# A fifth gather buffer in the first attention pass: the normalised node rows are parked in DRAM meanwhile

## The chip, the cores and the metric

One NeuronCore of a Trainium2 chip runs the whole program. The metric is device time in microseconds for one execution. TensorE multiplies matrices, VectorE and ScalarE work on rows, GpSimd issues the indirect gathers and scatters here, SyncE (SP) issues the plain transfers; 16 DMA engines move the data.

## The reference, cut to what matters

Four layers work on a graph of 3125 nodes with 256 features and 100,000 edges sorted by target. Each layer adds a graph part and a mixing part, both on the normalised rows, to the node features x, and then an expert or feed-forward part. The first layer's graph part is an attention over edges:

```
xn = layernorm(x)
Q, K, V = xn @ Wq, xn @ Wk, xn @ Wv               # 8 heads of 32
s = sum over a head of Q[dst] * K[src] * 32**-0.5
m = max over the edges of a target of s, and 0
w = exp(s - m[dst])
out = (sum over a target of V[src] * w) / (sum of w + 1e-8)
out = layernorm(xn + (out @ Wo + bo))
out = layernorm(out + gelu(out @ w1 + b1) @ w2 + b2)
x = x + out + mixing(xn)
```

The rows xn are needed twice: for Q, K, V and the mixing ahead of the attention, and as the residual behind it.

## The kernel before, in words

The 3125 rows are 25 tiles of 125. The node features stay in SBUF as X, [128, 25, 256] in float32, over the whole program. During the first layer the normalised rows are held as A, of the same size, made by `DenseStart` beside the first sort of edges. `DenseStart` also writes the keys and values of each node as one row of 512 floats (2 KB) to the DRAM table `a_table`, and the queries to `a_queries`.

`sort_edges` runs twice, for the main edges (name `em`) and for those of the first expert part (name `eg`). In each, SP loads key and tile rows per group of 8 columns of edges, at most three groups ahead (L340 to L356), VectorE and TensorE find each edge's slot, and GpSimd scatters the edges, 8 scatters per group (L414 to L420). GpSimd has its own list of groups and follows at its own pace. Beside the second sort runs `DenseMix`: it adds the mixing part to X tile by tile (reading A on TensorE, 25 tiles), and at group 33 SP parks X in the DRAM tensor `a_parked` (L2201 to L2207), so that X's room is free in the attention.

`edge_rows` then reads the sorted slots back (`net_mr_data`), loads the queries into Q behind them (`load_queries`, L1978), and makes the masks.

`edge_pass` is the attention over edges. The edges stand in 125 groups of 8 slots x 125 rows. Per group GpSimd issues 8 indirect gathers, each with 128 rows of 2 KB from `a_table`, into one of RING buffers (L591 to L601). Group g waits before its first gather until `slot_summed` says that TensorE has summed group g - RING. Then, per group g:
- VectorE `score` (L758 to L790) waits for the gathers, multiplies the keys in place with the queries, sums them per head, and takes the top;
- ScalarE takes exp; VectorE `send` (L792 to L806) multiplies the values in place with the weights, one turn of the loop later, behind `score` of the next group;
- TensorE `sum_slots` (L642 to L650) adds the 8 slots in PSUM and frees the buffer; later `total` and VectorE's `scale` and `add` bring the group into `acc`.

Each block of BLOCK = 4 groups has further work: two scans over the running maxima and what follows them (`scan`, `fall_behind`, `lower`) on VectorE. The order of the instructions of every engine is written out by the loops over i at the end of each engine's block; nothing is scheduled by a planner.

The ring in this pass is three buffers of its own (`ae_rows`) and one in X's room (`more=[spare]`, the first 16 of X's 25 tiles, seen as 8 slots of 512 floats). Other small tensors of the pass are lent tiles 16 to 24 of X. Every gather into the X room is shown as `net_X` in the trace.

Behind the pass, `finish_heads` divides on VectorE; beside it, SP issues X's return (`take_back`, L1982). `turn_rows` transposes the result. `project` loads the weights of Wo and multiplies; VectorE adds bias and A (L1461, L1463). SP waits for X's return inside `project` (`wait_back`). Stages are blocks with a barrier of all engines at the end, so a stage ends when its last engine, SP included, is through its list.

`shares` splits a transfer of 125 partitions into two, of 112 and of 13.

Of the kernel before, what the change touches and what calls it, by code (L numbers as in the profile page):

```python
# [5 lines left out]
F32 = mybir.dt.float32  # L6
# [6 lines left out]
N = 3125  # L13
NP = 125
T = N // NP
D = 256
# [3 lines left out]
class Scope:  # L20
# [5 lines left out]
    def __init__(self, nc, name):  # L26
        self.nc, self.name, self.stack, self.mine = nc, name, ExitStack(), []
# [69 lines left out]
def shares(to, of):  # L97


    parts = to.shape[0]  # L100
    if parts <= WIDE or parts == 128:
        return [(to, of)]
    return [(to[0:WIDE], of[0:WIDE]), (to[WIDE:parts], of[WIDE:parts])]
# [1104 lines left out]
def flat(ap):  # L1208
    return ap.rearrange("p a b -> p (a b)")
# [156 lines left out]
def turn_rows(nc, rows, turned, const, name, halves=2, send=None):  # L1366


    with Scope(nc, name) as k:
        bank = [k.ps(f"bank{b}", [128, 4, 128]) for b in range(4)]  # L1370
        made, copied = k.sem("made"), [k.sem("copied_act"), k.sem("copied_dve")]
        jobs = [(h, c) for h in range(halves) for c in range(7)]
        with nc.Block() as block:
            @block.sync
            def _(sp):
                if send is not None:
                    send(sp)

            @block.tensor
            def _(pe):  # L1380
                for n, (h, c) in enumerate(jobs):
                    if n >= 4:

                        pe.wait_ge(copied[n % 2], (n - 4) // 2 + 1)
                    for j, t in enumerate(TILES[c]):
                        ins = pe.transpose(bank[n % 4][:, j, 0:NP], rows[0:NP, t, h * 128:(h + 1) * 128], const["eye"][0:NP, 0:NP])
                    ins.then_inc(made, 1)

            def copies(eng, which, copy):
                for n, (h, c) in enumerate(jobs):  # L1390
                    if n % 2 != which:
                        continue
                    eng.wait_ge(made, n + 1)
                    m = len(TILES[c])
                    copy(turned[:, h, CHUNKS[c][0]:CHUNKS[c][0] + m * NP].rearrange("p (j n) -> p j n", n=NP), bank[n % 4][:, 0:m, 0:NP]).then_inc(copied[which], 1)

            @block.scalar
            def _(act):
                copies(act, 0, act.copy)

            @block.vector
            def _(dve):
                copies(dve, 1, dve.tensor_copy)
# [351 lines left out]
def fill(nc, pairs):  # L1755

    with nc.Block() as block:  # L1757
        @block.vector
        def _(dve):
            for to, value in pairs:  # L1760
                dve.memset(to, value)
# [72 lines left out]
def table_rows(table):  # L1834
    return table.rearrange("(t p) w -> p t w", p=NP)
# [111 lines left out]
def halves(xt):  # L1947
    return [xt[:, 0, :], xt[:, 1, :]]


def experts(nc, xt, weights, E, func, y, name, **more):
    perceptron(nc, halves(xt) if not isinstance(xt, list) else xt, weights, E, func, y, name, **more)
# [3 lines left out]
class DenseStart:  # L1956
# [6 lines left out]
    def __init__(self, nc, k, I, X, const):  # L1963
        self.nc, self.I, self.X, self.const = nc, I, X, const
        self.A, self.P2 = k.sb("A", [128, T, D]), k.sb("P2", [128, 2, D])
        self.table = nc.dram_tensor("a_table", (N + 1, 2 * D), F32, kind="Internal").ap()
        self.parked = nc.dram_tensor("a_parked", (N, D), F32, kind="Internal").ap()
        self.queries = nc.dram_tensor("a_queries", (N, D), F32, kind="Internal").ap()
        self.x_loaded, self.x_parked, self.x_back, self.q_loaded = (k.own_sem(n) for n in ("x_loaded", "x_parked", "x_back", "q_loaded"))

    def load_x(self, sp):
        for to, of in shares(self.X[0:NP, :, :], table_rows(self.I["x"])):
# [7 lines left out]
            sp.dma_start(to, of).then_inc(self.q_loaded, 16)  # L1980

    def take_back(self, sp):  # L1982
        for to, of in shares(self.X[0:NP, :, :], table_rows(self.parked)):
            sp.dma_start(to, of).then_inc(self.x_back, 16)

    def wait_back(self, sp):
        sp.wait_ge(self.x_back, 32)
# [41 lines left out]
    def sync_end(self, sp):  # L2029
        sp.wait_ge(self.zeroed, 16)  # L2030
        for n in range(2):
            sp.wait_ge(self.stored[n], 16 * len(range(n, T, 2)))
            sp.wait_ge(self.q_stored[n], 16 * len(range(n, T, 2)))
# [157 lines left out]
class DenseMix:  # L2191
# [9 lines left out]
    def sync(self, sp, i):  # L2201
        if i == 2:
            sp.dma_start(self.bo[:, :], self.I["L0_mix_bo"].unsqueeze(0)).then_inc(self.loaded, 16)
        if i == T + 8:
            sp.wait_ge(self.added, T)
            for to, of in shares(table_rows(self.start.parked), self.X[0:NP, :, :]):
                sp.dma_start(to, of).then_inc(self.start.x_parked, 16)  # L2207

    def sync_end(self, sp):
        sp.wait_ge(self.loaded, 16)  # L2210
# [35 lines left out]
def layer0_graph(nc, I, X, start, edge, const):  # L2246
    with Scope(nc, "a0") as k:
        A, Q_all, Q, keys_values, parked = start.A, start.Q, start.Q[:, 0:T, :], start.table, start.parked
        with Scope(nc, "a3") as j:


            acc = j.sb("acc", [128, T + 1, 8 * 33])
            fill(nc, [(acc[:, :, :], 0.0), (Q_all[:, T, :], 0.0)])
            with nc.Block() as block:
                @block.sync
                def _(sp):
                    sp.wait_ge(start.x_parked, 32)
                    sp.wait_ge(start.q_loaded, 32)
            spare = X[:, 0:16, :].rearrange("p (s a) f -> p s (a f)", s=8)
            edge_pass(nc, edge, keys_values, "dot", 8, 32, 2 * D, Q_all, 32 ** -0.5, acc, const, "ae", ring=3, more=[spare], lent=X[0:8, 16:24, :].rearrange("p a f -> p (a f)"),  # L2260
                      lent_whole=flat(start.P2[0:8, :, :])[:, 0:BLOCK * NP], lent_top=X[:, 24, 0:128].rearrange("p (n h) -> p n h", h=8))
            finish_heads(nc, acc, 8, 32, Q, "a_fin", eps=1e-8, send=start.take_back)
        B = Q
        with Scope(nc, "a4") as j:
            XT = j.sb("XT", [128, 2, N])
            turn_rows(nc, B, XT, const, "a_turn2")
            project(nc, halves(XT), I["L0_gnn_Wo_w"], D, put_rows(B, add=A), "a_o", bias=I["L0_gnn_Wo_b"], send=start.wait_back)
            tile_norm(nc, B, B, "a_n1", gain=I["L0_gnn_ln1_g"], shift=I["L0_gnn_ln1_b"])
            turn_rows(nc, B, XT, const, "a_turn3")
            experts(nc, XT, [(I["L0_gnn_ffn_w1"], I["L0_gnn_ffn_b1"]), (I["L0_gnn_ffn_w2"], I["L0_gnn_ffn_b2"])], 1, ACT.Gelu, B, "a_mlp")  # L2270
            tile_norm(nc, B, B, "a_n2", gain=I["L0_gnn_ln2_g"], shift=I["L0_gnn_ln2_b"], add_to=X)
# [1146 lines left out]
```

## Time and profile before

| what | value |
|---|---|
| time, median of 3 | 11325.29 us (11321.05 to 11327.91) |
| profiled execution, span | 11363.0 us |
| PE, DVE, ACT, POOL busy | 65%, 53%, 21%, 53% of the span |
| gathers of this pass by POOL, into `ae_rows` | 752, 720.5 us busy |
| gathers of this pass by POOL, into `net_X` | 248, 237.0 us busy |
| DMA in the whole run | 903.72 MB, mean 80 GB/s |

The profile is of one execution of its own; the page gives no time for it beside its span, which is 0.33% above the median of the timed runs. PE is TensorE, PEld its weight loads, DVE VectorE, ACT ScalarE, POOL GpSimd. A line such as `L601 POOL DMA_INDIRECT` is source line 601. `<-` in a group's idle part names what the engine had waited for; `issue` is time in which it waited for nothing that the profile shows. Names ending in `q`, as in `SPq`, are the issue of DMAs by that engine, not the transfer.

### The profile page before, as it was taken

What the parts mean: (1) busy time and instruction counts of PE and PEld (TensorE: products, weight loads), DVE (VectorE), ACT (ScalarE), POOL (GpSimd) and SP (SyncE); (2) the same over time, 40 slices, a digit from 0 to 9 for tenths busy, and PEclk for the clock granted to TensorE, in tenths of its full rate; (3) what the DMA queues carried; (4) which work ended last, traced back from release to release, by engine and by line L of the source; (5) the groups of instructions that cost most, each with busy time, mean ns of one, the idle gap of its engine ahead of it and who ended that gap; (6) DMA issues with size and microseconds to landing.
All of it is one profiled execution on the core that took longest, in us unless ns stands there. A gap on an engine that the chain in (4) does not pass through costs nothing. (4 is left out here: it accounts for less than half of the span.)

```text
span 11363.0 us, 113972 instructions
## 1 busy us (share of the span) xinstructions
PE 7439.6 (65%) x32472; PEld 5905.3 (52%) x32472; DVE 6038.7 (53%) x17050; ACT 2345.9 (21%) x5596; POOL 6028.1 (53%) x6164
## 2 busy tenths in 40 slices
PE   6873284177775588836777477788639657776637
PEld 4552164155554488735666335566527545555424
DVE  8994486288987322241222246777631245554466
ACT  0330010011111255410122021244212111111101
POOL 2777477577772177707777306777510147775000
PEclk9675555578877777868889688888769877777768
DMA  2331031366665111834333602222723234448000
GB/s 70 93 93 36 10 131 57 79 199 197 196 192 101 32 23 22 20 56 120 105 106 104 50 9 62 54 54 54 41 80 110 81 95 109 109 109 87 8 4 25
DMA packets 478953, 903.72 MB, mean 80 GB/s; under 512 B 173805, under 2 KB 290696, under 8 KB 477582
## 3 DMA queue, kind: packets, MB, share of 16 engines
q0 software_dynamic: 277568, 621.62, 27.5%
q1 hardware_dynamic: 200772, 274.87, 8.3%
q8 instruction: 271, 4.44, 0.2%
q14 instruction: 342, 2.79, 0.1%
HBM read 827.17 MB, written 68.88 MB: 79 GB/s over the span
## 5 line engine op out<-in xcount | busy, mean ns | idle before, releaser
L601 POOL DMA_INDIRECT ee_rows<-e_table,net_mr_data x1000 | 1007.8, 1008 | 773.9 <-POOLq L1757 459.2
L601 POOL DMA_INDIRECT ge_rows<-g_table,net_mr_data x1000 | 955.4, 955 | 489.6 <-issue 302.6
L935 POOL DMA_INDIRECT ce_rows<-c_table,net_mr_data x1000 | 946.9, 947 | 322.5 <-issue 212.6
L419 POOL DMA_INDIRECT main_slots<-em_load,em_where x784 | 815.7, 1040 | 455.6 <-issue 259.4
L601 POOL DMA_INDIRECT ae_rows<-a_table,net_mr_data x752 | 720.5, 958 | 304.6 <-issue 227.1
L601 POOL DMA_INDIRECT be_rows<-b_table,bx_br_data x728 | 692.9, 952 | 286.8 <-issue 220.4
L958 PE MATMUL ce_part_ps<-ce_rows,net_eye 125*125 125x256 f32 x2000 | 589.3, 460 | 359.7 <-DMA ce_rows<-c_table,net_mr_data 359.6
L958 PEld LDWEIGHTS ce_part_ps<-ce_rows,net_eye 125*125 125x125 f32 x2000 | 453.9, 233 | 493.3 <-DMA ce_rows<-c_table,net_mr_data 405.8
L419 POOL DMA_INDIRECT gat_slots<-eg_load,eg_where x512 | 519.8, 1015 | 306.2 <-issue 171.5
L649 PE MATMUL ge_to_act<-ge_rows,net_eye 125*125 125x256 f32 x2000 | 591.0, 461 | 10.4 <-ACT ge_part L725 7.0
L649 PE MATMUL ee_to_act<-ee_message,net_eye 125*125 125x256 f32 x2000 | 563.5, 445 | 49.1 <-DVE ee_part L806 47.4
L1123 DVE TENSOR_TENSOR c_acc<-c_acc,ce_total_ps 125x512 f32 x125 | 86.0, 688 | 913.0 <-PE ce_total_ps L966 913.0
L649 PEld LDWEIGHTS ge_to_act<-ge_rows,net_eye 125*125 125x125 f32 x2000 | 471.1, 239 | 112.7 <-DVE ge_part L806 10.7
L649 PEld LDWEIGHTS ee_to_act<-ee_message,net_eye 125*125 125x125 f32 x2000 | 449.4, 228 | 142.1 <-DVE ee_part L806 50.4
L674 PE MATMUL ge_total_ps<-ge_part,ge_hot 125*125 125x272 f32 x500 | 212.6, 566 | 326.4 <-DVE g_acc L852 324.0
L674 PE MATMUL ae_total_ps<-ae_part,ae_hot 125*125 125x264 f32 x500 | 205.3, 551 | 336.4 <-DVE a_acc L852 334.9
L649 PE MATMUL ae_to_act<-ae_rows,net_eye 125*125 125x256 f32 x1504 | 411.4, 436 | 16.1 <-ACT ae_part L725 9.6
L376 PE MATMUL em_look_ps<-em_table,em_hot_tT 25*128 25x125 f32 x1568 | 304.6, 367 | 160.7 <-DVE em_hot_tT L402 159.5
L376 PEld LDWEIGHTS em_look_ps<-em_table,em_hot_tT 25*128 25x128 f32 x1568 | 279.6, 272 | 233.9 <-DVE em_hot_tT L402 211.6
L649 PEld LDWEIGHTS ae_to_act<-ae_rows,net_eye 125*125 125x125 f32 x1504 | 336.2, 226 | 86.6 <-DVE ae_part L806 18.2
L674 PE MATMUL ee_total_ps<-ee_part,ee_hot 125*125 125x264 f32 x500 | 184.7, 504 | 244.8 <-DVE e_acc L852 241.4
L771 DVE TENSOR_TENSOR ge_term<-ge_rows,ge_own_ps 125x64 f32<-125x64 f32 x125 | 27.7, 221 | 571.7 <-DMA ge_rows<-g_table,net_mr_data 571.7
(1006 smaller groups left out, 18208.7 us busy)
## 6 DMA issues: line engine op xcount, KB each, us to landing
em_key_row<-main_keys SPq DMA_DIRECT2D x98, 512.0 KB
f_w<-in_L_ffn_W_dram SPq DMA_DIRECT2D x40, 1024.0 KB, 5.1
eg_key_row<-gat_keys SPq DMA_DIRECT2D x64, 512.0 KB
ce_rows<-c_table,net_mr_data POOLq DMA_INDIRECT x1000, 2.8
ee_rows<-e_table,net_mr_data POOLq DMA_INDIRECT x1000, 2.6
ge_rows<-g_table,net_mr_data POOLq DMA_INDIRECT x1000, 2.8
main_slots<-em_load,em_where POOLq DMA_INDIRECT x784
b_own_rows<-bx_kept SPq DMA_DIRECT2D x100, 125.0 KB
```

The lines of the kernel that those rows point to most:

```text
L376: ins = pe.matmul(look_ps[i % 2][:, u, 0:NP], hot_tT[:, i % 2, u * 128:(u + 1) * 128], table[:, i % 2, u, 0:NP], start=True, stop=True)
L419: pool.indirect_dma_start(edge["slots"], bass.IndirectOffsetOnAxis(ap=where[:, c:c + 1], axis=0), load[:, c, :], None).then_inc(scattered, 16)
L601: pool.indirect_dma_start(rows[n][:, s, :], None, table, bass.IndirectOffsetOnAxis(ap=data[:, g, s, 0:1].bitcast(I32), axis=0)).then_inc(g ...
L649: ins = pe.matmul(part_ps(g), const["eye"][0:NP, 0:NP], values(g)[:, s, :], start=(s == 0), stop=(s == SLOTS - 1))
L674: ins = pe.matmul(total_ps[0:NP, q, 0:WA], hot[0:NP, g % HOTS, q * NP:(q + 1) * NP], part[0:NP, g % PARTS, :], start=True, stop=True)
L771: dve.tensor_tensor(term[0:NP, :, :], r[0:NP, :, VW:VW + H], own_ps[g % 2][0:NP, 0:H].unsqueeze(1).to_broadcast([NP, SLOTS, H]), ALU.add). ...
L935: pool.indirect_dma_start(rows[:, g % RING, s, :], None, table, bass.IndirectOffsetOnAxis(ap=data[:, g, s, 0:1].bitcast(I32), axis=0)).the ...
L958: pe.matmul(part_ps[g % 2][0:NP, 0:D], const["eye"][0:NP, 0:NP], rows[0:NP, g % RING, s, :], start=(s == 0), stop=(s == SLOTS - 1)).then_i ...
L1123: dve.tensor_tensor(at, at, total_ps[g % 2][0:NP, :, :], ALU.add).then_inc(added, 1)
```

## The change

A gets its own DRAM tensor. It is stored there behind X, beside the second sort, once TensorE has read its last tile (`made`). Its first 16 tiles are a fifth buffer in the pass. Behind the pass A is loaded ahead of X, and SP waits for it in `turn_rows`, so that it is in place for `project`. Two more waits are added: for the store in front of the pass, for the load in `turn_rows`. The ring's semaphores are five instead of four.

```
@@ DenseStart.__init__
-        self.x_loaded, self.x_parked, self.x_back, self.q_loaded = (k.own_sem(n) for n in ("x_loaded", "x_parked", "x_back", "q_loaded"))
+        self.parked_rows = nc.dram_tensor("a_parked_rows", (N, D), F32, kind="Internal").ap()
+        self.x_loaded, self.x_parked, self.x_back, self.q_loaded, self.rows_parked, self.rows_back = (k.own_sem(n) for n in (
+            "x_loaded", "x_parked", "x_back", "q_loaded", "rows_parked", "rows_back"))
@@ DenseStart
     def take_back(self, sp):
+        for to, of in shares(self.A[0:NP, :, :], table_rows(self.parked_rows)):
+            sp.dma_start(to, of).then_inc(self.rows_back, 16)
         for to, of in shares(self.X[0:NP, :, :], table_rows(self.parked)):
             sp.dma_start(to, of).then_inc(self.x_back, 16)
+
+    def wait_rows(self, sp):
+        sp.wait_ge(self.rows_back, 32)
@@ DenseMix.sync
             for to, of in shares(table_rows(self.start.parked), self.X[0:NP, :, :]):
                 sp.dma_start(to, of).then_inc(self.start.x_parked, 16)
+            sp.wait_ge(self.made, T + 1)
+            for to, of in shares(table_rows(self.start.parked_rows), self.A[0:NP, :, :]):
+                sp.dma_start(to, of).then_inc(self.start.rows_parked, 16)
@@ layer0_graph
                     sp.wait_ge(start.x_parked, 32)
+                    sp.wait_ge(start.rows_parked, 32)
                     sp.wait_ge(start.q_loaded, 32)
-            spare = X[:, 0:16, :].rearrange("p (s a) f -> p s (a f)", s=8)
-            edge_pass(..., ring=3, more=[spare], ...)
+            spare, spare2 = (rows[:, 0:16, :].rearrange("p (s a) f -> p s (a f)", s=8) for rows in (X, A))
+            edge_pass(..., ring=3, more=[spare, spare2], ...)
@@ layer0_graph, a4
-            turn_rows(nc, B, XT, const, "a_turn2")
+            turn_rows(nc, B, XT, const, "a_turn2", send=start.wait_rows)
```

## Rows read from the trace of the kernel before

**Rows 1.** Source view of L601: duration ns min/median/max, first and last start.

```profile
L601 POOL DMA_INDIRECT ae_rows<-a_table,net_mr_data x752: 940/946/1480, 2191.9 to 3554.4; - x188
```

**Rows 2.** Timeline, VectorE, four group starts: start us, length us, then the instruction.

```profile
2204.59 2.29 DVE L762 TENSOR_TENSOR ae_rows<-ae_rows,ae_own_ps 125x2048 f32<-125x2048 f32 x1 [13.24 <-DMA ae_rows<-a_table,net_mr_data]
...
2284.90 2.29 DVE L762 TENSOR_TENSOR ae_rows<-ae_rows,ae_own_ps 125x2048 f32<-125x2048 f32 x1 [0.83 <-DMA ae_rows<-a_table,net_mr_data]
...
2318.16 2.29 DVE L762 TENSOR_TENSOR net_X<-net_X,ae_own_ps 125x2048 f32<-125x2048 f32 x1 [2.60 <-DMA net_X<-a_table,net_mr_data]
...
3345.79 2.29 DVE L762 TENSOR_TENSOR net_X<-net_X,ae_own_ps 125x2048 f32<-125x2048 f32 x1 [1.97 <-DMA net_X<-a_table,net_mr_data]
```

**Rows 3.** Waits, 2318.1 to 3345.8: us in total, times, longest.

```profile
POOL net_X L601 <- PE ae_to_act L649: 64.6, 24, 4.4
POOL net_X L601 <- issue: 51.2, 168, 0.3
DVE net_X L762 <- DMA net_X<-a_table,net_mr_data: 49.4, 25, 3.2
...
DVE ae_rows L762 <- DMA ae_rows<-a_table,net_mr_data: 5.3, 15, 0.7
```

**Rows 4.** Windows: length, PE, PEld, DVE, ACT, POOL busy (count), PEclk, DMA share, GB/s.

```profile
2318.10:3345.80 1027.70, 746.95 (x2736) 582.90 (x2735) 922.17 (x1153) 167.65 (x528) 736.18 (x769) 0.80 0.68 197
...
3391.20:3570.70 179.50, 106.89 (x358) 81.43 (x357) 125.42 (x156) 18.48 (x61) 94.70 (x99) 0.74 0.87 152
```

**Rows 5.** Timeline, three first gathers on GpSimd, three group starts on VectorE.

```profile
3464.13 0.94 POOL L601 DMA_INDIRECT ae_rows<-a_table,net_mr_data  x1 [4.50 <-PE ae_to_act L649]
...
3480.40 0.94 POOL L601 DMA_INDIRECT net_X<-a_table,net_mr_data  x1 [6.38 <-PE ae_to_act L649]
...
3490.41 0.94 POOL L601 DMA_INDIRECT ae_rows<-a_table,net_mr_data  x1 [0.30 <-issue]
...
3488.31 2.29 DVE L762 TENSOR_TENSOR ae_rows<-ae_rows,ae_own_ps 125x2048 f32<-125x2048 f32 x1 [4.99 <-DMA ae_rows<-a_table,net_mr_data]
3502.22 2.29 DVE L762 TENSOR_TENSOR net_X<-net_X,ae_own_ps 125x2048 f32<-125x2048 f32 x1 [4.66 <-DMA net_X<-a_table,net_mr_data]
3515.87 2.29 DVE L762 TENSOR_TENSOR ae_rows<-ae_rows,ae_own_ps 125x2048 f32<-125x2048 f32 x1 [3.87 <-DMA ae_rows<-a_table,net_mr_data]
```

**Rows 6.** Waits of GpSimd, 3391.2 to 3570.7.

```profile
POOL ae_rows L601 <- PE ae_to_act L649: 22.8, 5, 4.7
...
POOL net_X L601 <- PE ae_to_act L649: 18.9, 3, 6.6
```

**Rows 7.** Second sort: SP's issue of X's store, and the source view of the scatters.

```profile
1666.08 5.79 SPq L2207 DMA_DIRECT2D a_parked<-net_X  x2
...
L419 POOL DMA_INDIRECT gat_slots<-eg_load,eg_where x512: 952/958/1986, 1439.6 to 2130.0; - x171
```

**Rows 8.** Windows behind the pass, while X is loaded.

```profile
3612.00:3614.00 2.00, 0.00 (x0) 0.00 (x0) 1.93 (x5) 0.00 (x0) 0.00 (x0) 0.50 0.87 234
...
3626.00:3628.00 2.00, 2.00 (x21) 1.96 (x20) 1.56 (x3) 1.23 (x3) 0.00 (x0) 1.00 0.37 33
```

**Rows 9.** Timeline behind the pass: X's load, the division, the projection.

```profile
3610.80 5.61 SPq L1984 DMA_DIRECT2D net_X<-a_parked  x2
...
3612.75 8.47 DVE L1779 TENSOR_TENSOR a_Q<-a_acc,a_fin_inverse 125x256 f32<-125x256 f32 x25
...
3629.81 0.41 SPq L1427 DMA_DIRECT2D a_o_w<-in_L_gnn_Wo_w_dram  x1
...
3633.63 24.54 PE L1439 MATMUL a_o_bank<-a_o_w,a_XT 128*125 128x256 f32 x100 [4.58 <-DMA a_o_b<-in_L_gnn_Wo_b_dram]
```

**Rows 10.** Timeline of SP's issues in front of the pass.

```profile
2152.30 9.72 SPq L1980 DMA_DIRECT2D a_Q<-a_queries  x2
...
2162.88 0.70 SPq L460 DMA_DIRECT2D main_nodes<-mr_nodeT  x1
2174.38 0.25 SPq L462 DMA_DIRECT2D mr_prev<-main_nodes  x1
```

More of the change, by code:

```diff
@@ L2257, in _ @@
                     sp.wait_ge(start.x_parked, 32)
+                    sp.wait_ge(start.rows_parked, 32)
                     sp.wait_ge(start.q_loaded, 32)
-            spare = X[:, 0:16, :].rearrange("p (s a) f -> p s (a f)", s=8)
-            edge_pass(nc, edge, keys_values, "dot", 8, 32, 2 * D, Q_all, 32 ** -0.5, acc, const, "ae", ring=3, more=[spare], lent=X[0:8, 16:24, :].rearrange("p a f -> p (a f)"),
+            spare, spare2 = (rows[:, 0:16, :].rearrange("p (s a) f -> p s (a f)", s=8) for rows in (X, A))
+            edge_pass(nc, edge, keys_values, "dot", 8, 32, 2 * D, Q_all, 32 ** -0.5, acc, const, "ae", ring=3, more=[spare, spare2], lent=X[0:8, 16:24, :].rearrange("p a f -> p (a f)"),
                       lent_whole=flat(start.P2[0:8, :, :])[:, 0:BLOCK * NP], lent_top=X[:, 24, 0:128].rearrange("p (n h) -> p n h", h=8))
```

## The prediction

> **What bounds the kernel now.** I read the page first: the chain that ended last holds only the last half percent of the run, so it says nothing of the stage that changes. I then read the first attention pass by itself: the gathers of GpSimd, the waits of GpSimd and VectorE over 24 full turns of the ring, the order of time on VectorE, and the same three for the last 13 groups, which behave otherwise.
>
> The pass starts its gathers at 2191.9 us and has 1000 of them, eight for each of 125 groups [rows 1]. Three of four groups go into `ae_rows`, the fourth into the borrowed room in X. VectorE starts the group in X at 2318.16 and, 24 turns of the ring later, at 3345.79 [rows 2]: (3345.79 - 2318.16) / 24 = 42.82 us for four groups. In this stretch GpSimd waits 24 times, 64.6 us in all, for TensorE to have summed the group that sits in the buffer that it wants next, and each time it is the buffer in X; all its other gaps are the 0.30 us between two gathers (51.2 / 168) [rows 3]. VectorE waits 49.4 + 5.3 us for gathers to land [rows 3]. So the two engines wait for each other in a ring of four buffers, and neither sets the pace alone:
> - GpSimd alone: a gather is 736.18 / 769 = 0.957 us [rows 4], with the gap 1.26 us, 32 of them about 40.4 us. By the waits: 42.82 - (64.6 - 24 x 0.30) / 24 = 42.82 - 2.39 = 40.43.
> - VectorE alone: 42.82 - 54.7 / 24 = 40.54 us.
>
> Why a wait once in four groups, always for X? Once in four groups VectorE has the block work (two scans and the steps behind them). It is then late with its multiplication, TensorE sums late, and the buffer that is due next is the one in X.
>
> The last 13 groups are another regime. There the gathers land late and VectorE starts groups at 3488.31, 3502.22 and 3515.87: 13.9 and 13.7 us apart, although GpSimd began to fill the buffers of these three groups at 3464.13, 3480.40 and 3490.41, 16.3 and 10.0 us apart [rows 5]. Landings that keep an even step whatever the step of the issues are the work of the transfer itself: 8 gathers of 256 KB in 13.75 us, 152 GB/s at 0.87 DMA share, against 197 GB/s at 0.68 before [rows 4]. (These groups are padding by the index table: all their slots name one row.) The last gathers are issued at 3554.4 [rows 1]. Here the DMA engines bound, and GpSimd's waits (22.8 + 18.9 us [rows 6]) cost nothing.
>
> **The change, part by part.** I sum in the profiled execution's own time, a span of 11363.0 us; the median of the timed runs is 11325.3, 0.33% less, and I carry the difference over unscaled.
>
> 1. Fifth buffer. Group g now waits for group g-5. The buffer due next has then been out of use for a whole group's fill longer, 8 x 1.26 = 10.1 us; the waits it removes are 64.6 / 24 = 2.7 us each [rows 3]. So GpSimd should never wait in the even part. What is late next? VectorE at 40.54 against GpSimd's 40.43 per four groups. VectorE falls behind by 0.1 us per turn, some 3 us over 27 turns, well under the 10.1 of new slack, so GpSimd runs free up to group 111. What decides the end of the pass is when GpSimd issues the first padding group, because from there the DMA engines work at 13.75 us a group and VectorE (10.1) catches up. Gain: 24 x 2.39 = 57.4, and the two or three waits just outside my 24 turns (the groups in X before 2318 and after 3346) at 2.4 each, 4.8: **-62 us**. Bounds: if VectorE's own pace came out 0.8 us per turn worse than the waits say, 40 us; above, nothing in the even part can give more than GpSimd's 2.69 x 26 = 70.
> 2. The padded tail: **0**, by the even landings. Were it the wait for buffers and not the transfer, 41.7 - 8 x 0.30 = 39 us more would come out (a rival below).
> 3. Parking A. Two more DMAs (3.2 MB in two pieces) on SP's queue, behind those of X, issued at about 1672. X's two took SP 5.8 us [rows 7]. Behind them SP has to issue the tile and key rows of the second sort, so VectorE may stand still once, for at most the 16 us that 3.2 MB take in step 4. The cover is GpSimd's list of scatters: 512 of them run from 1439.6 to 2130.0 [rows 7], 10.8 us for each of 64 groups. When SP parks X, at 1666.08 [rows 7], which the code puts at group 33, GpSimd has done (1666 - 1440) / 10.8 = 21 groups; it has 12 groups or 130 us of work in hand. The wait `made >= T + 1` is on TensorE's work that the wait `added >= T` in front of it already needs, so it costs nothing. Should the writes hold the scatters themselves up: the longest of the 512 took 1.99 us, the median 0.96 [rows 7], so over those 16 us, twelve scatters, at most 12 us; as X's parking is among the 512, I take **0**. If the cover of VectorE's stall were gone, up to 16 us. The new wait for `rows_parked` in front of the pass (before 2191.9) stands 500 us after the store: **0**.
> 4. Bringing A back. SP now issues A and then X when the pass has ended. Before: X issued at 3610.80, transfer at 234 GB/s from 3612, done by 3628 (33 GB/s in the last 2 us) [rows 8], so 3.2 MB take 16 us. The attention output is divided on VectorE until 3621.2 and turned until the weights of the output projection are asked for at 3629.81 and TensorE starts at 3633.63 [rows 9]. With the change: A is there by 3628, before the turning stage ends, so the wait for `rows_back` costs 0 by itself. But the X transfer follows it, about 27 to 30 us for both from 3612: until 3639 to 3642. SP can't finish issuing X's second piece until there is room in its queue: of the query load, which was queued behind another, SP needed 9.7 us [rows 10] instead of 5.6, so SP leaves the division stage at 3610.8 + 5.6 + 9.7 = 3626, 5 us after VectorE. The projection's weights are then issued at about 3634.5, behind X in the same queue. That a small transfer waits there is in the trace: the 62 KB of `nodeT`, issued at 2162.88 behind the query load, let SP go on only at 2174.38 [rows 10]. So the weights land about 2 us after X, and TensorE starts at 3642 to 3644 instead of 3633.6. **+10 us** (the 5 us of SP lie inside it). Bounds: 5 if the weights pass X and only SP's issue counts; 22 if both transfers go as slowly as the query load did from its issue to the end of the small one behind it (22.1 us for each of the two, 2152.3 to 2174.4), so that they end at about 3655. X's own wait ends inside the projection, which runs to 3658: 0.
>
> Of the queue, the Trainium skill (DMA: Bandwidth & Descriptors, Queues, rings and completion order) says that each DMA engine consumes descriptors of a ring in order, and that SP owns one row of rings. The 11.5 us of `nodeT` agree [rows 10]. Were the rule not to hold here, the sum would be +5 in place of +10.
>
> Sum: -62 + 10 = -52. Profiled: 11363 - 52 = 11311; timed: 11325.3 - 52 = **11273 us**, 0.46% less.
>
> **Rivals.**
> - A, the tail is shortened too (6%). For it: GpSimd does wait 41.7 us there. Against it: the even landings. Time: 11273 - 39 = 11234. A page's rule speaks for this one: the Trainium skill (same page, Specifications) puts the limit of HBM for one core at about 358 GB/s. By it a group of 2.1 MB would be in after 5.9 us, the tail would not be bound by the transfer, and the fifth buffer would give the 39 us. The 152 GB/s of the tail do not agree with that limit [rows 4].
> - B, VectorE is the bound and GpSimd's wait only moves (8%). Its need of 40.54 is worked out from waits, and pauses that the view doesn't call waits may be hidden in it or appear. If each turn kept 42.0 us, the gain would be 27 x 0.8 = 22, less 10 of step 4: 11313.
> - C, slower (4%). One mechanism: the two bulk loads behind the pass. If the weights wait for both at the slow rate of the query load and the pass keeps the 42.8 us because TensorE's sum, not the ring, is late, then 0 + 22 gives 11347. It decides from the point at which the gain of the pass is below the delay behind it. For it: step 4 is certain to cost something, on the path, since nothing else runs there. Against it: in the first nine groups, before the ring had filled up with late buffers, VectorE started one every (2284.90 - 2204.59) / 8 = 10.04 us [rows 2], so TensorE's sums can keep that step.
> - D, the buffer is not used as a fifth (1%): the ring's length is `ring + len(more)`, so it is; time 11335.
>
> **How the numbers follow.** Forecast 81%: own range 11260 (gain 70, cost 5) to 11307 (gain 40, cost 22). A 6%, B 8%, C 4%, D 1%. The range should leave out 2 in 10: 11255 to 11308 leaves out A and most of B, C, D. What a measurement can tell from no change is 0.2%, 22.7 us, so faster is below 11302.6 and slower above 11348. Faster: nearly all of the forecast and A, 0.86; same: the rest of it, B, D and most of C, 0.11; slower: 0.03.
>
> **What will show it.** In the profile after: no wait of GpSimd for TensorE up to the padding groups; the group of X, now one of five, started by VectorE every 50.5 us; VectorE's waits for gathers in the even part near 0 after the first turns; the first padding group issued about 62 us earlier, then still 13.7 us a group with longer landings; the last gather issued about 62 us after an equally early start; in the sort, one wait of VectorE for key rows at 1680 that leaves the last scatter at 2130; the first matmul of the projection about 32 us after SP issues the loads, where it was 22.8. I am wrong if GpSimd still waits once per turn (step 1), if the tail goes faster than 13 us a group (step 2), if the last scatter is later (step 3), or if the projection's start moves by less than 5 or more than 22 us (step 4).

## The result, and the profile after

The kernel after takes 11282.69 us (median of 5 runs, 11276.37 to 11288.97) against 11323.20 us (11318.17 to 11327.91) for the kernel before: a ratio of 0.9963, 95% interval 0.9952 to 0.9974, 40.5 us less. The forecast was 11273 us in a range of 11255 to 11308. Its direction held, and the time lies 9.7 us above the number forecast.

The profiled execution of after has a span of 11287.2 us, against 11363.0 before. That difference of 75.8 us is not the change's: in the first experiment below, e1, the instructions of the kernel before have a span of 11323.4 us. So I read the change in the stages that it touches, not in the spans.

Gathers of the first attention pass in after, source view of L601 (duration ns min/median/max, first and last start), answering [rows 1]:

```profile
L601 POOL DMA_INDIRECT ae_rows<-a_table,net_mr_data x600: 942/946/1868, 2194.6 to 3459.0; - x150
L601 POOL DMA_INDIRECT net_X<-a_table,net_mr_data x200: 942/946/1822, 2224.7 to 3473.4; - x100
L601 POOL DMA_INDIRECT a_A<-a_table,net_mr_data x200: 940/946/1820, 2234.7 to 3489.2; - x100
```

A is a fifth buffer with 25 of the 125 groups. The last gather starts 1294.6 us after the first one; before it was 1362.5. The first padding group, group 112, has its first gather 1139.2 us after the first one of all, where it was 1193.3.

The waits of GpSimd and VectorE in after, 2320 to 3300 (us in total, times, longest), answering [rows 3]:

```profile
POOL ae_rows L601 <- issue: 136.8, 449, 0.3
POOL net_X L601 <- issue: 46.6, 153, 0.3
POOL a_A L601 <- issue: 46.0, 151, 0.3
...
POOL ae_rows L601 <- PE ae_to_act L649: 3.4, 11, 0.3
POOL net_X L601 <- PE ae_to_act L649: 1.5, 5, 0.3
DVE ae_rows L762 <- DMA ae_rows<-a_table,net_mr_data: 0.5, 1, 0.5
POOL a_A L601 <- PE ae_to_act L649: 0.3, 1, 0.3
```

GpSimd's 24 waits for TensorE, up to 4.4 us each, are gone: what is still put down to TensorE is no longer than the 0.3 us between any two gathers. VectorE's 54.7 us of waiting for gathers are gone too.

Group starts of VectorE in after (start, length, instruction), answering [rows 2]; groups 9, 49, 50, 51, 52, 53 and 109:

```profile
2299.89 2.27 DVE L762 TENSOR_TENSOR a_A<-a_A,ae_own_ps 125x2048 f32<-125x2048 f32 x1
...
2707.30 2.27 DVE L762 TENSOR_TENSOR a_A<-a_A,ae_own_ps 125x2048 f32<-125x2048 f32 x1
2716.39 2.28 DVE L762 TENSOR_TENSOR ae_rows<-ae_rows,ae_own_ps 125x2048 f32<-125x2048 f32 x1
2725.56 2.28 DVE L762 TENSOR_TENSOR ae_rows<-ae_rows,ae_own_ps 125x2048 f32<-125x2048 f32 x1
2735.48 2.29 DVE L762 TENSOR_TENSOR ae_rows<-ae_rows,ae_own_ps 125x2048 f32<-125x2048 f32 x1
2747.97 2.27 DVE L762 TENSOR_TENSOR net_X<-net_X,ae_own_ps 125x2048 f32<-125x2048 f32 x1
...
3319.67 2.27 DVE L762 TENSOR_TENSOR a_A<-a_A,ae_own_ps 125x2048 f32<-125x2048 f32 x1
```

None has an idle time behind it. Three steps of 9.1 to 9.9 us and one of 12.5 us (the block work) repeat; over 25 blocks (3319.67 - 2299.89) / 25 = 40.79 us for four groups, where it was 42.82.

The first gathers of groups 9 and 109 on GpSimd:

```profile
2284.95 0.95 POOL L601 DMA_INDIRECT a_A<-a_table,net_mr_data  x1 [0.30 <-issue]
...
3302.90 0.95 POOL L601 DMA_INDIRECT a_A<-a_table,net_mr_data  x1 [0.30 <-issue]
```

That is (3302.90 - 2284.95) / 25 = 40.72 us for four groups. Neither engine waits for the other any more: each runs at its own pace, and the two paces are 0.1 us apart.

Windows of after (us, then PE, PEld, DVE, ACT, POOL busy, PEclk, DMA share, GB/s), the even part and the padded tail, answering [rows 4]:

```profile
2320.00:3300.00 980.00, 713.88 (x2740) 562.88 (x2739) 923.82 (x1154) 167.69 (x528) 745.48 (x770) 0.83 0.72 207
3330.00:3480.00 150.00, 94.81 (x334) 73.33 (x333) 110.93 (x139) 18.32 (x59) 96.19 (x99) 0.76 0.90 157
```

Behind the pass in after, SP's issues and the first matmuls of the projection, answering [rows 9]:

```profile
3553.80 6.06 SPq L1986 DMA_DIRECT2D a_A<-a_parked_rows  x2
3555.75 8.47 DVE L1779 TENSOR_TENSOR a_Q<-a_acc,a_fin_inverse 125x256 f32<-125x256 f32 x25
3559.91 16.54 SPq L1988 DMA_DIRECT2D net_X<-a_parked  x2
...
3577.01 7.33 PE L1386 MATMUL a_turn_bank<-net_eye,a_Q 125*128 125x125 f32 x50 [24.33 <-PEq L1231]
...
3585.10 0.41 SPq L1427 DMA_DIRECT2D a_o_w<-in_L_gnn_Wo_w_dram  x1
3585.56 0.35 SPq L1427 DMA_DIRECT2D a_o_b<-in_L_gnn_Wo_b_dram  x1
3590.62 9.63 PE L1439 MATMUL a_o_bank<-a_o_w,a_XT 128*125 128x256 f32 x35 [6.29 <-DMA a_o_b<-in_L_gnn_Wo_b_dram]
```

VectorE has divided by 3564.2, but SP is busy issuing X's load until 3576.45 and the turning stage starts only then. From the issue of the return to the first matmul it is 36.8 us, where it was 22.8.

VectorE's starts of groups 111 and 124, in before, in e1 and in after:

```profile
3391.29 2.29 DVE L762 TENSOR_TENSOR net_X<-net_X,ae_own_ps 125x2048 f32<-125x2048 f32 x1 [4.95 <-DMA net_X<-a_table,net_mr_data]
...
3570.59 2.29 DVE L762 TENSOR_TENSOR ae_rows<-ae_rows,ae_own_ps 125x2048 f32<-125x2048 f32 x1 [3.81 <-DMA ae_rows<-a_table,net_mr_data]
```

```profile
3396.48 2.29 DVE L762 TENSOR_TENSOR net_X<-net_X,ae_own_ps 125x2048 f32<-125x2048 f32 x1 [4.53 <-DMA net_X<-a_table,net_mr_data]
...
3570.62 2.29 DVE L762 TENSOR_TENSOR ae_rows<-ae_rows,ae_own_ps 125x2048 f32<-125x2048 f32 x1 [3.56 <-DMA ae_rows<-a_table,net_mr_data]
```

```profile
3340.23 2.29 DVE L762 TENSOR_TENSOR ae_rows<-ae_rows,ae_own_ps 125x2048 f32<-125x2048 f32 x1 [2.24 <-DMA ae_rows<-a_table,net_mr_data]
...
3513.64 2.29 DVE L762 TENSOR_TENSOR a_A<-a_A,ae_own_ps 125x2048 f32<-125x2048 f32 x1 [3.17 <-DMA a_A<-a_table,net_mr_data]
```

Where the time went, worked out from these rows and the same ones of e1:

| part | before | e1 | after | after less before | after less e1 |
|---|---|---|---|---|---|
| first gather to VectorE's start of group 111 | 3391.29 - 2191.9 = 1199.4 | 3396.48 - 2195.8 = 1200.7 | 3340.23 - 2194.6 = 1145.6 | -53.8 | -55.1 |
| group 111 to group 124, the padded tail | 179.3 | 174.1 | 173.4 | -5.9 | -0.7 |
| last group to the issue of the return | 40.2 | 40.3 | 40.2 | 0 | -0.1 |
| return issued to first matmul of the projection | 22.8 | 23.8 | 36.8 | +14.0 | +13.0 |
| sum | | | | -45.7 | -42.9 |

### The profile page after: what moved, and what is told of

Read it like the earlier page. It is cut to its first block and busy times, and to the rows that moved or that the text cites. A ratio compares the mean times of both kernels' runs of the same rounds, so it can differ in the third digit from the quotient of the medians.

```text
span 11287.2 us, 113983 instructions
## 1 busy us (share of the span) xinstructions
PE 7395.2 (66%) x32472; PEld 5878.9 (52%) x32472; DVE 6040.4 (54%) x17050; ACT 2346.6 (21%) x5596; POOL 6034.7 (53%) x6164
## 5 line engine op out<-in xcount | busy, mean ns | idle before, releaser
L601 POOL DMA_INDIRECT ee_rows<-e_table,net_mr_data x1000 | 1005.5, 1006 | 778.5 <-POOLq L1757 465.7
L601 POOL DMA_INDIRECT ge_rows<-g_table,net_mr_data x1000 | 955.2, 955 | 483.6 <-issue 302.9
L601 POOL DMA_INDIRECT be_rows<-b_table,bx_br_data x728 | 691.5, 950 | 286.6 <-issue 220.4
L601 POOL DMA_INDIRECT ae_rows<-a_table,net_mr_data x600 | 579.4, 966 | 246.0 <-issue 177.9
L649 PE MATMUL ge_to_act<-ge_rows,net_eye 125*125 125x256 f32 x2000 | 588.4, 459 | 10.7 <-ACT ge_part L725 7.3
L649 PEld LDWEIGHTS ge_to_act<-ge_rows,net_eye 125*125 125x125 f32 x2000 | 468.8, 238 | 112.5 <-DVE ge_part L806 10.7
L649 PE MATMUL ae_to_act<-ae_rows,net_eye 125*125 125x256 f32 x1200 | 355.7, 462 | 14.3 <-ACT ae_part L725 7.7
L3099 POOL DMA_INDIRECT f_back<-f_sorted_out,f_slot x50 | 47.3, 947 | 530.2 <-PEq L3093 515.3
```

Source lines behind the costliest of these rows:

```text
L601: pool.indirect_dma_start(rows[n][:, s, :], None, table, bass.IndirectOffsetOnAxis(ap=data[:, g, s, 0:1].bitcast(I32), axis=0)).then_inc(g ...
L649: ins = pe.matmul(part_ps(g), const["eye"][0:NP, 0:NP], values(g)[:, s, :], start=(s == 0), stop=(s == SLOTS - 1))
L3099: pool.indirect_dma_start(back[:, n % RING, :], None, sorted_out, bass.IndirectOffsetOnAxis(ap=slot[:, n % T, n // T:n // T + 1], axis=0)) ...
```

## The experiments

Each was timed beside the kernel before on the same chip; the chips differ by up to 0.3% on the kernel before, so a saving is read against its own neighbour.

| run | time | before beside it | ratio, 95% interval |
|---|---|---|---|
| e1 unused tensor | 11335.17 | 11330.28 | 1.0002, 0.9993 to 1.0011 |
| e2 parking alone | 11345.58 | 11330.28 | 1.0013, 1.0004 to 1.0022 |
| e3 fifth buffer alone | 11279.36 | 11330.28 | 0.9956, 0.9942 to 0.9969 |
| e4 X behind the weights | 11282.61 | 11330.28 | 0.9958, 0.9945 to 0.9972 |
| e5 after, again | 11276.89 | 11320.85 | 0.9966, 0.9952 to 0.9980 |
| e6 128 zero rows | 11120.56 | 11320.85 | 0.9820, 0.9804 to 0.9836 |
| e7 e4 and e6 | 11102.29 | 11320.85 | 0.9809, 0.9792 to 0.9825 |
| e8 seven gathers | 11253.31 (one run) | 11320.85 | |
| e9 zero rows, four buffers | 11180.15 | 11357.61 | 0.9842, 0.9825 to 0.9858 |
| e10 lighter VectorE, four buffers | 11315.29 (one run) | 11357.61 | |

**The new tensor, without its use.** The kernel before with

```
+        self.parked_rows = nc.dram_tensor("a_parked_rows", (N, D), F32, kind="Internal").ap()
```

> The kernel before with the new DRAM tensor declared and never used, so that every later DRAM tensor stands where it stands in the changed kernel. It serves as a second profile of the kernel before, too. The profile of before has a span of 11363.0 us against timed runs of 11318 to 11328; the one of after 11287.2 against 11276 to 11289. Outside the first layer the two profiles differ by 32 us more in favour of after (the pass of the expert part 15, later stages the rest). Theory A, chance of the one execution: this kernel is timed within 5 us of before (11323), and its profile shows those stages at other lengths again. Rival B, the place of the DRAM tensors changes how fast the later gathers go: this kernel is timed 5 us or more away from before. The first attention pass, from the first gather to the issue of X's return, stays at 1418.9 us under both.

No difference in time, so where the tensors lie has no effect that can be measured. Its profiled span is 11323.4 us, 39.6 less than the profile of before with the same instructions, and the expectation that the pass would stay at 1418.9 us missed: it takes 1415.1. The excess of the profile of before lies in several places. The second edge pass took 982.4 us in e1 and 999.3 in before; the padded groups of the first pass step at 13.40 us in e1 and at 13.79 in before; the passes of the three later layers take 1311.1, 1450.4 and 1449.5 us in e1 and 1317.6, 1458.6 and 1453.7 in before. The last experiment below, e10, has four buffers too and ran on a chip on which the kernel before takes 11349.63 to 11366.82 us. It shows nearly the figures of the profile of before: 13.77, 1318.4, 1458.6 and 1453.7. So that profile looks like one from such a chip; which chip it came from is not on record. Differences of a few us are therefore better read against e1.

**Parking without the fifth buffer.** After with

```
-            edge_pass(..., ring=3, more=[spare, spare2], ...)
+            edge_pass(..., ring=3, more=[spare], ...)
```

> The change without the fifth buffer: A is parked and brought back as in the changed kernel, the ring stays at four. Theory A (the two parts add): from the issue of A's return to the first matmul of the output projection about 37 us instead of 22.8, in all 13 us more than before, timed 11336; the store beside the second sort makes VectorE wait for key rows about 13 us once and doesn't move the last scatter. Rival B (the store costs too, as the last scatter came 2.6 us later in the profile of after): 11339 or more, with the last scatter later than the first one by more than 691.6 us. Rival C (the return hides under the division and the turning): within 3 us of before.

15.3 us slower. The delay sits where the forecast put it: the return is issued at 3606.16 and the projection starts at 3643.02, 36.9 us later. The pace of the pass is that of before (24 waits of GpSimd, 64.0 us; four groups in (3346.93 - 2320.13) / 24 = 42.78 us), its padded groups step at 13.36 us, and the scatters of the sort end 691.6 us after their first one, as in after. It was 690.4 in before and 694.1 in e1, both without the parking.

**The fifth buffer without parking.** After without the store and the load of A and the waits on them.

```
-            for to, of in shares(table_rows(self.start.parked_rows), self.A[0:NP, :, :]):
-                sp.dma_start(to, of).then_inc(self.start.rows_parked, 16)
-        for to, of in shares(self.A[0:NP, :, :], table_rows(self.parked_rows)):
-            sp.dma_start(to, of).then_inc(self.rows_back, 16)
```

> The change without its transfers: five buffers, A neither stored nor brought back, so the rows that are added behind the output projection are what the gathers left in A. Theory A: the pass takes 1359 us from the first gather to the issue of X's return, and the return costs what it cost before, 22.8 us to the projection's first matmul; timed 11323 - 60 = 11263. Rival B (part of the gain comes from somewhere other than the pass, or A's transfers cost less than 13 us): more than 11270.

50.9 us faster, where about 60 was expected. The pass, first gather to the issue of the return, is 1359.1 us (after 1359.2), and the projection starts 23.7 us behind that issue. SP's list and the projection:

```profile
3553.03 5.30 SPq L1986 DMA_DIRECT2D net_X<-a_parked  x2
...
3572.97 0.41 SPq L1427 DMA_DIRECT2D a_o_w<-in_L_gnn_Wo_w_dram  x1
...
3576.75 13.47 PE L1439 MATMUL a_o_bank<-a_o_w,a_XT 128*125 128x256 f32 x54 [4.54 <-DMA a_o_b<-in_L_gnn_Wo_b_dram]
```

So the two halves of the change add up: the pass is 1359 us with or without the parking, 54 to 60 us shorter than with four buffers (1413.2 in e2, 1415.1 in e1, 1418.9 in before), and the stretch behind it is 13 to 14 us longer with or without the buffer.

**X loaded behind the weights.** In after, SP issues A's return as before, then turns, asks for the weights, and only then issues X; the wait for X goes to the next turning stage.

```
-        for to, of in shares(self.X[0:NP, :, :], table_rows(self.parked)):
-            sp.dma_start(to, of).then_inc(self.x_back, 16)
+    def take_x_back(self, sp):
+        for to, of in shares(self.X[0:NP, :, :], table_rows(self.parked)):
+            sp.dma_start(to, of).then_inc(self.x_back, 16)
-    project(..., send=start.wait_back)
+    project(..., send=start.take_x_back)
-    turn_rows(nc, B, XT, const, "a_turn3")
+    turn_rows(nc, B, XT, const, "a_turn3", send=start.wait_back)
```

> The changed kernel with X's return issued behind the weights of the output projection, and waited for two stages later; A's return stays where it is. Theory A (the weights stand in SP's queue behind X, and SP can't leave the division stage until X's second piece is issued): both delays go, from the issue of A's return to the first matmul about 23 to 24 us, timed 11283 - 13 = 11270. Rival B (the delay is A's own transfer, which the turning stage waits for): still 33 us or more, timed 11280. Rival C (X's transfer now runs beside the projection and the norm behind it and delays the norm's small loads): the projection starts early, but the first perceptron is not reached earlier than in the changed kernel.

```profile
3560.12 5.70 SPq L1986 DMA_DIRECT2D a_A<-a_parked_rows  x2
...
3579.38 0.41 SPq L1427 DMA_DIRECT2D a_o_w<-in_L_gnn_Wo_w_dram  x1
...
3580.24 10.12 SPq L1990 DMA_DIRECT2D net_X<-a_parked  x2
3587.01 24.48 PE L1439 MATMUL a_o_bank<-a_o_w,a_XT 128*125 128x256 f32 x100 [8.39 <-DMA a_o_b<-in_L_gnn_Wo_b_dram]
```

26.9 us instead of 36.8: 9.9 of the 14.0 come back, where all of it was expected. They aren't given back behind the projection: the next stage that loads weights, the perceptron, asks for them 91.7 us after the issue of A's return instead of 102.1. The timed runs show less of it, 47.7 us saved against 40.5 and 44.0 of after on other chips. The other 4 are in the last line: the matmul starts 7.6 us after the weights are issued, where it was 3.8 in [rows 9], although X is issued behind them. The likely reason, not shown apart, is that the small load shares the DMA engines with the large one right behind it.

**After, again**, on another chip.

> The changed kernel once more, as the one that the others of this call are compared with. 40 us below before, 11290 where before is at 11330; the first pass 1359 to 1363 us from the first gather to the issue of A's return, and 37 us from there to the projection's first matmul.

44.0 us faster; the pass is 1359.4 and the return 35.9 us. It is the neighbour for the next three.

**128 zero rows instead of one.** The padding slots of all the gather tables name row N, which holds zeros. Here the tables get 128 such rows, and the slot of partition p names row N + p.

```
-    pool.memset(pad[:, :, 0].bitcast(I32), N)
+    pool.iota(pad[:, :, 0].bitcast(I32), pattern=[[0, G * SLOTS]], base=N, channel_multiplier=1)
-    nc.dram_tensor("a_table", (N + 1, 2 * D), ...)      # and the other tables
+    nc.dram_tensor("a_table", (N + 128, 2 * D), ...)
```

> The changed kernel with 128 zero rows at the end of each of the five gather tables instead of one; the empty slots of the edge list in partition p name zero row p, so that the rows of one gather are all different. In the padded groups of the changed kernel a gather of 128 times 2 KB comes every 1.7 us; in the passes of the third and fourth layer, with rows of 544 and 1088 bytes, the DMA engines are busy to 1.0 there at 42 and 80 GB/s, so also 13.3 to 13.7 us a group whatever the bytes. Theory A (the slots all name one row, and reads of one row come one after the other, some 13 ns each): the padded groups come at the pace of the others, 10.2 us, and landings at 3.7 us; 13 groups by 3.2 us in the first pass, 41 us, and about as much in the fourth layer's pass, less in the third's: timed 80 to 130 us below the changed kernel. Rival B (the padded groups are bound by the bytes or by the number of transfers in flight): the tail keeps 13.4 us a group and the time stays.

156.3 us faster than after beside it. The even part is untouched, and the padded groups now go at its pace:

```profile
2320.00:3300.00 980.00, 715.99 (x2741) 563.53 (x2740) 923.63 (x1153) 168.07 (x529) 745.84 (x769) 0.83 0.72 207
3340.00:3440.00 100.00, 71.85 (x282) 56.35 (x280) 91.11 (x112) 15.66 (x49) 75.94 (x80) 0.83 0.94 208
```

208 GB/s where after had 157. Stage by stage, against e5: the first pass with its return 1390.2 instead of 1430.1 us, the passes of the three later layers 1270.1, 1412.8 and 1408.3 instead of 1312.0, 1451.9 and 1446.5. That is 39.9 + 41.9 + 39.1 + 38.2 = 159 us, the whole of the gain. The expectation of 80 to 130 us was too low because it left out the second layer's pass and counted less for one of the others; the rows of the fourth layer's table are 1056 bytes long, not 1088.

**Both.** The edits of e4 and e6 together.

> The zero rows, and X's return behind the weights of the projection. Theory A: 10 us less than with the zero rows alone, as the profiles of the single edit showed (26.9 instead of 36.8 us to the projection's first matmul). Rival B (the 10 us are given back behind the projection, where X's transfer then runs): within 4 us of the zero rows alone.

11102.29 us (11097.51 to 11104.81), 1.9% under before, the fastest version of this study. The projection starts 26.9 us after the return is issued, 36.1 in e6. The timed difference to e6 is 18.3 us; 9.2 of it is seen at this place, and its pass begins 4.9 us earlier, which no edit explains.

**Seven gathers of eight**, from the sixth group on.

```
-                    for s in range(SLOTS):
+                    for s in range(SLOTS - (name == "ae" and g >= RING)):
```

> The changed kernel, but after the ring's first round the eighth gather of each group is left out in the first pass; VectorE and TensorE do the same work on what is left in the buffer. Theory A (with five buffers VectorE alone sets the pace of the even groups, 40.64 us for four; in the padded groups the transfer does): the even groups keep 40.6 us for four, GpSimd now waits about 5 us in each group for TensorE, and the padded groups fall from 13.4 to 13.4 x 7/8 = 11.7 us. Rival B (GpSimd's issue sets the pace, 40.4 us for 32 gathers): four even groups take 36 us. Rival C (the padded groups are bound by waits for buffers, not by the transfer): they keep 13.4 us.

```profile
POOL ae_rows L601 <- PE ae_to_act L649: 78.6, 29, 6.2
POOL net_X L601 <- PE ae_to_act L649: 28.7, 11, 5.3
POOL a_A L601 <- PE ae_to_act L649: 26.2, 7, 5.7
```

With an eighth less to issue, GpSimd waits 133.5 us in 2320 to 3300, and VectorE still needs (3313.96 - 2295.65) / 25 = 40.73 us for four groups, from its start of group 9 to that of group 109. That is the pace of after within 0.1 us: fewer gathers don't make the even part faster, because VectorE needs that long by itself. In the tail the first seven groups still step by 10.7 us, out of the lead that GpSimd now has; the six from 3407.00 to 3476.11 step by 11.5 us, near 13.34 x 7/8 = 11.7. The DMA engines move 158 GB/s there (3340 to 3450), as in the tail of after: the rows read set the pace, not the ring.

**Zero rows with four buffers**: the edit of e6 on the kernel before.

> The kernel before with the 128 zero rows: four buffers, nothing of A moved. Theory A (the two edits act on different stretches): the even groups keep 42.8 us for four and GpSimd waits once in each four for the buffer in X, and the padded groups now run the same way, 10.7 us each; the pass takes about 112 / 4 x 0.0 + 125 x 10.7 + 65 = 1400 us from the first gather to the issue of X's return, against 1324 with five buffers and zero rows; timed 11320 - 156 + 53 + about 6 more, near 11175. Rival B (with the padded groups fast, the fifth buffer isn't needed): within 20 us of the five buffers with zero rows, 11120 to 11140.

The pass is 3584.5 - 2192.6 = 1391.9 us against 3515.3 - 2195.6 = 1319.7 in e6: with the tail's own limit gone, the fifth buffer gives 72.2 us instead of 59.7. In the tail of e9, VectorE starts group 111 at 3390.22 and group 123 at 3533.26, 11.9 us each, and GpSimd waits for TensorE again:

```profile
POOL net_X L608 <- PE ae_to_act L656: 17.2, 4, 5.3
...
POOL ae_rows L608 <- PE ae_to_act L656: 7.1, 4, 2.5
```

e6 has no wait for TensorE above 0.3 us there, and 10.3 us a group. The timed ratios, 0.9842 and 0.9820, are apart by 0.22%, some 25 us, where these places give 72 less 14, or 58. The chips explain most of that. On the chip of e9 and e10 the zero rows shorten the three later passes from 1318.4, 1458.6 and 1453.7 us (e10) to 1268.6, 1413.3 and 1408.3 (e9), 141 us in all, where the chip of e5 and e6 gains 119: e9 saves 21 us more outside this pass. The remaining 12 us are within the intervals, which overlap.

**A lighter VectorE with four buffers**: before, with the head sums over half of the features.

```
-dve.reduce_sum(term, r[0:NP, :, 0:D].rearrange(...), axis=AX.X)
+dve.reduce_sum(term, r[0:NP, :, 0:D // 2].rearrange(...), axis=AX.X)
```

> The kernel before with four buffers, where VectorE sums only half of each head's products in the first pass, so each group costs VectorE 1.1 us less and its output is not the reference's. Theory A (GpSimd waits in four buffers only because VectorE's burst in each block of four makes it late): with 4.4 us less work in four groups VectorE makes the burst up, GpSimd waits for nothing but its own issue and the even groups come in 40.4 us for four, as four buffers are then enough. Rival B (three buffers' worth of time behind a gather is too short in itself): GpSimd still waits about 2.4 us in four groups, 42.8 us or little less. Under both the padded groups keep 13.8 us.

```profile
2315.54 2.29 DVE L762 TENSOR_TENSOR net_X<-net_X,ae_own_ps 125x2048 f32<-125x2048 f32 x1 [2.28 <-DMA net_X<-a_table,net_mr_data]
...
3301.96 2.29 DVE L762 TENSOR_TENSOR net_X<-net_X,ae_own_ps 125x2048 f32<-125x2048 f32 x1 [2.01 <-DMA net_X<-a_table,net_mr_data]
```

(3301.96 - 2315.54) / 24 = 41.10 us for four groups, and GpSimd's 24 waits shrink from 64.6 to 19.6 us. Less the usual gap of 0.30 each, that is from 2.39 to 0.52 us a turn. So most of the wait in the ring of four came from VectorE being late once per block, as [rows 3] was read. It was expected to go away altogether (40.4 us) and doesn't; with one more buffer it does.

## Why the prediction was right, point by point

**Step 1, the fifth buffer, -62: measured -53.8 up to the tail, -55.1 against e1.** The mechanism held: GpSimd no longer waits, VectorE no longer waits, and five groups take 5/4 x 40.79 = 51.0 us where 50.5 was forecast for the group in X. The size missed by 7 to 8 us; what was mis-sized is the pace that each engine keeps when it doesn't wait. The step let GpSimd decide when the padding begins, at 40.43 us for four groups. It went at 40.72 with only the usual gaps: its gathers took 745.48 / 770 = 0.968 us each instead of 0.957. 27 turns x 0.29 = 7.8 us, and the first padding group was issued 54 us earlier (56 against e1), not 62. VectorE's own pace came out above its 40.54 us too, at 40.79 in after and 40.73 in e8, where GpSimd has time to spare. Part of that was the count: the view gives 25 waits of VectorE for the group in X, and the first of them, 2.60 us, lies ahead of the first of the 24 turns [rows 2]. Without it VectorE's pace is 42.82 - 52.1 / 24 = 40.65 us. What makes up the remaining 0.1 us, and why the gathers took 0.011 us longer, is not known.

**Step 2, the padded tail, 0: held.** It stayed a regime of its own. It steps at (3513.64 - 3340.23) / 13 = 13.34 us a group in after and at 13.79 in before, but e1 and e2, with four buffers, step at 13.40 and 13.36: the 0.45 us belong to the profile of before and not to the buffer. The deeper ring let the landings take 25.6 to 26.7 us each instead of 11 to 14. GpSimd still waits for TensorE in it, up to 5.6 us, and as forecast these waits cost nothing: e8 shows the rows read to be the limit. What the step called the bound of the DMA engines is one of the repeated row, though: with the rows spread they move 208 GB/s (e6). Rival A is out for this kernel. Its mechanism was real and hidden behind the one row: once the padding is spread, five buffers do shorten the tail (e6 against e9). The Trainium skill (DMA: Bandwidth & Descriptors, Specifications) puts the limit of HBM for one core at about 358 GB/s; the padded groups ran at 157 and, when their rows were spread, at 208, and none of these comes near that limit.

**Step 3, parking A, 0: held.** The stall came, and its cover held. SP in after, then VectorE's waits (1440 to 1900) and the scatters, answering [rows 7]:

```profile
1669.84 5.68 SPq L2214 DMA_DIRECT2D a_parked<-net_X  x2
1675.56 18.21 SPq L2217 DMA_DIRECT2D a_parked_rows<-a_A  x2
1693.82 2.03 SPq L346 DMA_DIRECT2D eg_tile_row<-gat_tiles  x1
```

```profile
DVE eg_hot_tT L402 <- DMA eg_key_row<-gat_keys: 25.3, 2, 12.7
```

The same wait in before:

```profile
DVE eg_hot_tT L402 <- DMA eg_key_row<-gat_keys: 12.4, 1, 12.4
```

The scatters in after:

```profile
L419 POOL DMA_INDIRECT gat_slots<-eg_load,eg_where x512: 952/958/2046, 1441.0 to 2132.6; - x171
```

SP is held for 18.2 us. One of VectorE's two waits, 12.6 us at the start of the sort, is in before too; the other, 12.7 us, is new (at most 16 were forecast). The scatters take 691.6 us from first to last instead of 690.4, and 694.1 in e1, which parks nothing of A: no cost that can be told from chance.

**Step 4, bringing A back, +10: measured +14.0, +13.0 against e1, within its 5 to 22.** This is the other term that was mis-sized; the matmul was forecast about 32 us behind the issue of the loads and came 36.8 behind. The order of events is the one forecast: SP late, X's transfer in front of the weights, the weights last. Two sizes in it were off. SP needed 16.5 us for the two pieces of X's load where 9.7 was taken from the query load [rows 10], which stood behind a smaller transfer; so SP left the division 12.2 us behind VectorE (3576.45 against 3564.2) and not 5. And both transfers together run until about 3589, 35 us for 6.4 MB where 27 to 30 was taken from the speed of one [rows 8]. The windows of after show the fall from one regime to the other:

```profile
3554.00:3564.00 10.00, 0.00 (x0) 0.00 (x0) 9.85 (x27) 0.00 (x0) 0.00 (x0) 0.50 0.99 214
3565.00:3575.00 10.00, 0.00 (x0) 0.00 (x0) 0.00 (x0) 0.00 (x0) 0.00 (x0) 0.50 1.16 172
```

214 GB/s, then 172 with both in flight. The weights, issued at 3585.10, let the matmul start 5.5 us later. e4 shows the place: X out of their way gives 9.9 us back. Of the order within a queue, the Trainium skill (DMA: Bandwidth & Descriptors, Queues, rings and completion order) says that each DMA engine takes descriptors in ring order, while a later one may finish before an earlier one. After agrees with the first half: the weights, behind X in the queue, are there at 3590.6, when the traffic of both loads has just ended (106 GB/s from 3588 to 3590, 1 GB/s from 3590 to 3592). No run here shows the second half. In e4 the weights stand ahead of X and still took 7.6 us instead of 3.8, so being first in the queue didn't keep them at their former 3.8 us.

**The sum and the rivals.** -55.1 - 0.7 - 0.1 + 13.0 = -42.9 at the places against e1, -40.5 and -44.0 timed on two chips, -52 forecast: 7 us from step 1 and 3 from step 4, both in the same direction. Against the profile of before the sum is -45.7, but 5.9 of that is its slower tail. Rival B foresaw VectorE as the bound with 42.0 us a turn; VectorE has become a bound, but at 40.79 us and level with GpSimd. Of rival C, the delay behind the pass is real (+15.3 in e2, without the buffer); that the pass would keep its 42.8 us is not. Rival D is out by the 200 gathers into A.

## What to carry to other kernels

One more buffer in this ring was worth the waits of the issuing engine and a little less, as both engines' own paces are close behind. Read such a pace from a stretch in which the engine never waits: the turn less its named waits came out 0.6 to 0.7% too low here for both. When a window holds one wait more than turns, leave the first one out. Take a second profile of the kernel before where differences of a few us matter. A large return should be issued behind the small loads that the next stage needs at once, and ahead of it only what that stage reads. Give padding indices of a gather rows of their own: the one edit outside the question asked here was worth 1.4%, over three times the change itself.

## What the runs showed of the hardware

- Gathers that all name one row of DRAM took the same time per row at each of three lengths. The tail of after reads 8 x 128 rows of 2048 bytes in 13.34 us, 13.0 ns a row. The tails of two later passes of after, with rows of 544 and of 1056 bytes, show it in their windows: 544 bytes at 42 to 43 GB/s are 12.8 ns, 1056 bytes at 82 GB/s are 12.9 ns, with the DMA engines counted as fully busy.

```profile
8050.00:8100.00 50.00, 34.47 (x128) 27.24 (x128) 26.66 (x62) 15.78 (x37) 35.02 (x35) 0.76 1.01 43
10300.00:10350.00 50.00, 31.50 (x102) 24.61 (x103) 22.45 (x48) 7.61 (x26) 31.20 (x34) 0.69 1.01 82
```

  With 128 rows in place of one, it is gone (e6). How few distinct rows are enough to bring it on wasn't tried, and why one row is slow isn't shown.
- On the chip on which the kernel before is 0.3% slower, these gathers are slower too: 13.77 us a group (e10), 13.4 ns a row. With distinct rows the three later passes take the same there as elsewhere, within 2 us (e9 against e6).
- SP's issue of a 3.2 MB load or store takes 5.3 to 6.1 us into an empty queue, 15.8 to 19.1 us right behind another of 3.2 MB (L1988 and L2217 of after and of e2, L1988 of e8), and 10.1 us behind the small loads of the weights (e4, e7). In after SP is free again at 3576.45, when about 4.4 of the 6.4 MB have been moved (197 GB/s from 3554.00 on).
